# Splitting the centred image instead of the normalised one, in a group-normalised attention block with three-term float32 products

## The chip, the cores and the metric

The kernel runs on one core of one Trainium2 chip. The metric is the device time in microseconds (us) of one execution, the median of several runs. All names of engines follow the profile: PE is TensorE's matmul, DVE is VectorE, ACT is ScalarE, POOL is GpSimd, SP is the engine that issues the DMAs.

## What is computed

The input x has 2 images of 512 channels and 4096 pixels, all in float32. Cut to what matters:

```python
xn  = group_norm(x, groups=32, eps=1e-5)             # (x - mean) / std, 16 channels a group
g   = mean(softmax(xn, over pixels) * xn, over pixels)   # one number for each channel
q   = proj(proj(xn, q_w1), q_w2)                     # 512 -> 256 -> 256
k   = proj(proj([g, xn], k_w1), k_w2)                # 1024 -> 256 -> 256
v   = proj([g, xn], v_w)                             # 1024 -> 256
out = x + proj(softmax(q.T @ k / 16) @ v, o_w)       # 256 -> 512
# proj(t, w) = relu((w @ t) * gain + bias)
```

## The kernel before, in words

**Three-term products.** TensorE gets each float32 operand as a rounded high part and a low part (operand minus high part), and each product is high·high + low·high + high·low. So each operand needs two passes over its elements before TensorE can read it: one that writes the high part (`x_hi`, `h_hi`, `wq_hi`, `w_hi`), one that writes the low part (`x_lo`, `h_lo`, `wq_lo`, `w_lo`).

**Stages of an image.** An image lies in SBUF as `x_img`, in 8 blocks of 512 pixels (4 chunks of 128 channels each). (1) Statistics give `rstd` and `neg_mean` for each channel (`channel_means`, `channel_variances`, `group_variance`, `coefficients`, L1241 to L1270; two tiny matmuls average over a group). (2) The query stage goes over the 8 blocks: normalise, split, first query projection (`q1`, 24 matmuls), relu, split, second projection (`q2`, 12 matmuls), store to DRAM. Beside it the exponentials and sums of the global vector g are taken over pairs of blocks (`global_exp` on ACT, `global_sum` on DVE), and the key and value weights are multiplied by the value gain and split, a quarter of their columns for each pair (`scale_values_weights`, `kv_weights_high`, `kv_weights_low`). (3) `k1` of key block 0 and the last `q2` run, then the small products with g (L983 to L990). (4) The key stage goes over the blocks again (x is loaded again into `x_blk`) for k and v. (5) The attention stage takes 32 tiles of 128 queries over all 4096 keys. During attention of image 0 the statistics and maxima of image 1 are taken piece by piece (`piece_stats`, L1120); the last tile (`last_step` on each engine) also carries the start of image 1.

**Who does what in the query stage.** For block n, DVE normalises `x_img` into `x_blk` (`x_normalise`, L1023, 4 instructions of 128x512), ACT rounds it to `x_hi` or `x_hi_odd` (`x_high_block`, L570, one cast of 128x2048), DVE subtracts to `x_lo` or `x_lo_odd` (`x_low_block`, L1031). The parity of the block picks the pair of buffers. TensorE's order is written out by hand (L964): q1(0), q1(1), q2(0), then q1(n), q2(n-1). ACT takes the relus (`finish_q1`, `finish_q2`), DVE rounds `h_hi` (`q1_high`, L1043), POOL subtracts `h_lo` (`h_low`, L281). `h_hi` has one buffer, so `q1_high(n)` waits until q2(n-1) has read it. DVE's order in the loop (L1295 to L1305) is: normalise, two `global_sum`, low part of x, `q1_high`. `k1` of block 0 waits until all four parts of `w_lo` are there (L977).

**Softmax maxima.** `e_bias` is minus the maximum of the whole image times `rstd`, so all eight block maxima (`next_max`, L1360, for image 0) come before the first exponential.

**The start.** For image 0, DVE takes `bn_stats` of each block as it lands, then the coefficient chain with three `next_max` woven in, while POOL makes `wq_lo` (L290). For image 1 the chain's second half (`coefficients`) comes behind the last context of image 0 (L1219 to L1224).

**The key stage** (`normalise` on POOL, L271): POOL subtracts the mean from a half block of `x_blk` and multiplies by `rstd` in place, 4 instructions of 128x256 for each half.

Each engine works through its own list in order, and semaphores join the lists; where the code writes a wait, everything behind it on that engine waits too.

Of the kernel before, what the change touches and what calls it, by code (L numbers as in the profile page):

```python
# [19 lines left out]
F32 = mybir.dt.float32  # L20
# [5 lines left out]
P = 128  # L26
# [39 lines left out]
def build(nc, x, w_proj, w_glob, w_out, affine, v_affine, ident_in, group_in, out):  # L66
    with ExitStack() as ctx:
# [19 lines left out]
        e_bias = sb("e_bias", [P, NC])  # L87
        e_part = sb("e_part", [P, NC, NPAIR])
        ex_part = sb("ex_part", [P, NC, NPAIR])
# [87 lines left out]
        first_stats, first_max, x_max_done = sem("first_stats"), sem("first_max"), sem("x_max_done")  # L177
        glob_step, wv_scaled = sem("glob_step"), sem("wv_scaled")
# [9 lines left out]
        x_arrived = sem("x_arrived")  # L188

        xq_norm, xkv_norm, xh_ready, xl_ready = sem("xq_norm"), sem("xkv_norm"), sem("xh_ready"), sem("xl_ready")  # L190
# [24 lines left out]

        HALVES = (slice(0, HALF), slice(HALF, BLK))

# [38 lines left out]
        def _(pool):  # L256
# [14 lines left out]
            def normalise(b, blk, h):  # L271

                pool.wait_ge(x_in[h], b * (16 * (NBLK - 1)) + blk * 16)
                pool.sem_inc(x_arrived, 1)
                cols = slice(h * HALF, (h + 1) * HALF)
                for c in range(NC):
                    last = nc.gpsimd.tensor_scalar(x_blk[:, c, cols], x_blk[:, c, cols], neg_mean[:, c:c + 1],  # L277
                                                   rstd[:, c:c + 1], ALU.add, ALU.mult)
                last.then_inc(xkv_norm, 1)

# [7 lines left out]
            def q_weights_low(b):  # L288
                pool.wait_ge(wq_hi_done, b + 1)
                nc.gpsimd.tensor_tensor(wq_lo[:], w_raw[:, 0:NWQ], wq_hi[:].bitcast(F32), ALU.subtract)\  # L290
                    .then_inc(wq_split, 1)

            def scale_values_weights(b, pair):

                pool.wait_ge(wkv_in, b * 16 + 16)
                cols = bass.ds(pair * W_COLS, W_COLS)
                weights = w_raw[:, NWQ + WV:NWQ + WV + NC, cols]
                nc.gpsimd.tensor_tensor(weights, weights, vaff[:, 0:1, cols].broadcast_to([P, NC, W_COLS]), ALU.mult)\  # L298
                    .then_inc(wv_scaled, 1)

            def kv_weights_low(b, pair):
                cols = bass.ds(pair * W_COLS, W_COLS)
                pool.wait_ge(wkv_hi_done, b * NPAIR + pair + 1)
                nc.gpsimd.tensor_tensor(w_lo[:, :, cols], w_raw[:, NWQ:, cols], w_hi[:, :, cols].bitcast(F32),  # L304
                                        ALU.subtract).then_inc(wkv_split, 1)
# [31 lines left out]
            def last_step(b, more_images):  # L337
                pt_low((b + 1) * NT - 1, (3,), last=True)
                if more_images:
                    q_weights_low(b + 1)  # L340
                for co in range(NC):
                    add_residual(b * NBLK + NBLK - 1, co, True)

            def image(b, more_images):

                h_low(b, 0)
                with pool.Fori(1, NPAIR) as pair:
                    h_low(b, pair * 2 - 1)
                    scale_values_weights(b, pair - 1)
                    h_low(b, pair * 2)  # L350
                    kv_weights_low(b, pair - 1)
                scale_values_weights(b, NPAIR - 1)
                kv_weights_low(b, NPAIR - 1)

                with pool.Fori(0, NBLK - 1) as blk:
                    for h in range(2):
                        normalise(b, blk + 1, h)
                    h_low(b, blk + NBLK)
# [15 lines left out]
            pool.wait_ge(const_in, 64)  # L374
            q_weights_low(0)
# [184 lines left out]
        def _(act):  # L560
            def q_weights_high(b):
                act.wait_ge(wq_in, b * 16 + 16)
                nc.scalar.copy(wq_hi[:], w_raw[:, 0:NWQ]).then_inc(wq_hi_done, 1)
# [6 lines left out]
            def x_high_block(b, n, hi, parts=(slice(0, BLK),)):  # L570

                act.wait_ge(xq_norm, b * Q_STEPS + n + 1)
                act.wait_ge(q1_ready, START + results(b, n, 0) - 2 * NO)
                for part in parts:
                    nc.scalar.copy(hi[:, :, part], x_blk[:, :, part]).then_inc(xh_ready, 2 // len(parts))

            def x_high_half(b, blk, h):
                act.wait_ge(xkv_norm, b * (2 * (NBLK - 1)) + 2 * (blk - 1) + h + 1)
# [38 lines left out]
            def global_exp(b, pair, chunks):  # L617

                for c in chunks:
                    act.wait_ge(ex_done, START + (b * NPAIR + pair) * NC + c - 1)  # L620
                    nc.scalar.activation(e_img[:, c % 2], x_img[:, c, bass.ds(pair * PAIR, PAIR)], ACT.Exp,
                                         bias=e_bias[:, c:c + 1], scale=rstd[:, c:c + 1],
                                         accum_out=e_part[:, c, bass.ds(pair, 1)]).then_inc(e_done, 1)

            def kv_weights_high(b, pair):
                for co in range(2, NC):
# [800 lines left out]
```

## Time and profile before

| | us |
|---|---|
| median of 3 runs | 2004.15 (2000.42 to 2006.67) |
| the profiled execution, own time | 2003.63 |
| its span, first to last instruction | 2001.8 |
| PE busy | 1906.6 (95%) |
| DVE busy | 1206.4 (60%) |
| ACT busy | 896.9 (45%) |
| POOL busy | 897.3 (45%) |
| mean granted clock of TensorE | 0.986 of full |

The profiled execution's own time is 1.8 us above its span and 0.5 us below the median. A share of busy time here is a mean over stages: the two query stages, 45 to 148 us and 1027 to 1123 us, look different from the rest.

### The profile page before, as it was taken

How to read it: one execution, taken by the hardware profiler on the slowest of the kernel's cores; microseconds unless marked ns; L12 is line 12 of the kernel's file. 1: busy time of each engine (PE TensorE's matmuls, PEld its weight loads, DVE VectorE, ACT ScalarE, POOL GpSimd, SP SyncE). 2: the span in 40 equal slices, each digit the busy share in tenths (PEclk: the TensorE clock that was granted, in tenths of full speed). 3: DMA queues.
4: the chain of work that ended last, by engine and by line, in shares of the span. 5: the costliest groups of instructions: out<-in, count | busy, mean ns of one | idle time of the engine just before them, and what ended most of it. 6: DMA issues, size and time to landing. Idle time of an engine off the chain costs nothing.

```text
span 2001.8 us, 31229 instructions
## 1 busy us (share of the span) xinstructions
PE 1906.6 (95%) x9656; PEld 1618.6 (81%) x9656; DVE 1206.4 (60%) x2244; ACT 896.9 (45%) x1283; POOL 897.3 (45%) x516
## 2 busy tenths in 40 slices
PE   1789999999999999999988899999999999999998
PEld 0678888888888888888867788888888888888886
DVE  8976666565556565655669666655554555555552
ACT  1654444444444444444457443444444443444343
POOL 0245534444444434444444462544445453444344
PEclk9889999999999999999989999999999999999999
DMA  6022234454544545455572221444545444444443
GB/s 239 32 74 73 68 96 115 132 125 132 130 132 119 141 100 141 113 142 125 134 267 79 84 63 52 119 109 121 123 118 133 111 118 105 121 105 120 121 118 102
DMA packets 223146, 232.74 MB, mean 116 GB/s; under 512 B 21504, under 2 KB 189696, under 8 KB 223104
## 3 DMA queue, kind: packets, MB, share of 16 engines
q1 hardware_dynamic: 223104, 232.23, 43.1%
q8 instruction: 21, 0.34, 0.1%
q14 instruction: 21, 0.17, 0.0%
HBM read 72.76 MB, written 25.17 MB: 49 GB/s over the span
## 4 chain that ended last, share of the span: by engine, by line
PE 84%; issue 6%; DVE 3%; POOL 2%; DMA 2%; SPq 1%; ACT 1%; POOLq 0%; DVEq 0%; ACTq 0%
PE ps L812 50%; PE ps L881 22%; PE ps L885 12%; POOL h_lo L285 1%; DMA x_img<-in_x_dram 1%; PE ps L895 1%; POOL w_lo L304 1%; SPq L445 1%; SPq L384 1%; DVE x_blk L1027 1%; DMA w_raw<-in_w_proj_dram 0%; DVE max_part L1362 0%; POOL pt_lo L311 0%; POOL w_raw L298 0%; DMA pt_raw<-turned_first 0%
## 5 line engine op out<-in xcount | busy, mean ns | idle before, releaser
L311 POOL TENSOR_TENSOR pt_lo<-pt_raw,pt_hi 128x1024 fp32r<-128x1024 f32 x256 | 619.6, 2436 | 780.2 <-ACT pt_hi L659 779.7
L1138 DVE TENSOR_SCALAR_CACHE_REDUCE probs<-ps 128x512 f32<-128x512 f32 x512 | 350.5, 690 | 507.4 <-PE ps L812 494.8
L881 PE MATMUL ps<-v_hl,pt_hi 128*128 128x512 f32 x2048 | 519.3, 395 | 1.1 <-ACT pt_hi L659 1.1
L881 PEld LDWEIGHTS ps<-v_hl,pt_hi 128*128 128x128 f32 x2048 | 369.1, 189 | 68.8 <-ACT pt_hi L659 1.5
L659 ACT CAST pt_hi<-pt_raw 128x1024 fp32r<-128x1024 f32 x256 | 267.3, 1044 | 329.3 <-DMA pt_raw<-probs 312.9
L812 PE MATMUL ps<-k_hi,q_hi 128*128 128x512 f32 x1024 | 399.3, 390 | 0.0
L812 PE MATMUL ps<-k_lo,q_hi 128*128 128x512 f32 x1024 | 398.9, 390 | 0.0
L812 PE MATMUL ps<-k_hi,q_lo 128*128 128x512 f32 x1024 | 398.7, 389 | 0.0
L1151 DVE STREAM_TRANSPOSE probs<-probs 128x1024 f32<-128x1024 f32 x248 | 308.9, 1245 | 112.3 <-ACT probs L651 99.3
L651 ACT ACTIVATE probs<-probs,neg_max 128x1024 f32<-128x1024 f32 x256 | 292.3, 1144 | 41.3 <-DVE neg_max L1163 41.3
L885 PEld LDWEIGHTS ps<-v_hl,pt_lo 128*128 128x128 f32 x2048 | 279.7, 191 | 22.6 <-POOL pt_lo L311 2.6
L885 PE MATMUL ps<-v_hl,pt_lo 128*128 128x256 f32 x2048 | 286.4, 283 | 1.1 <-POOL pt_lo L311 1.1
L812 PEld LDWEIGHTS ps<-k_hi,q_lo 128*128 128x128 f32 x1024 | 192.2, 188 | 40.3
L812 PEld LDWEIGHTS ps<-k_hi,q_hi 128*128 128x128 f32 x1024 | 192.4, 188 | 39.6 <-DVE probs L1138 0.8
L812 PEld LDWEIGHTS ps<-k_lo,q_hi 128*128 128x128 f32 x1024 | 192.4, 188 | 38.0
L673 ACT CAST ct_hi<-ps 128x256 fp32r<-128x256 f32 x64 | 23.8, 372 | 432.2 <-PE ps L895 432.2
L285 POOL TENSOR_TENSOR h_lo<-lin,h_hi 128x512 fp32r<-128x512 f32 x60 | 81.7, 1377 | 138.2 <-DVE h_hi L1047 105.8
L277 POOL TENSOR_SCALAR x_blk<-x_blk,neg_mean,rstd 128x256 f32<-128x256 f32 x112 | 77.4, 704 | 82.3 <-DMA x_blk<-in_x_dram 82.3
L268 POOL TENSOR_TENSOR y_out<-y_out,x_res 128x512 f32<-128x512 f32 x60 | 80.5, 1350 | 35.4 <-ACT y_out L680 35.4
L1189 DVE TENSOR_TENSOR q_lo<-q_raw,q_hi 128x256 fp32r<-128x256 f32 x64 | 72.7, 1138 | 9.1 <-ACT q_hi L645 9.1
L812 PE MATMUL ps<-w_hi,x_hi 128*128 128x256 f32 x256 | 72.7, 284 | 0.0
L1027 DVE TENSOR_SCALAR x_blk<-x_img,neg_mean,rstd 128x512 f32 (+1 forms) x72 | 72.1, 1061 | 0.8 <-issue 0.5
(133 smaller groups left out, 2196.6 us busy)
## 6 DMA issues: line engine op xcount, KB each, us to landing
pt_raw<-probs SPq DMA_DIRECT2D x1000, 128.0 KB, 2.7
x_res<-in_x_dram SPq DMA_DIRECT2D x96, 256.0 KB, 3.4
x_img<-in_x_dram SPq DMA_DIRECT2D x16, 1024.0 KB, 11.7
out_dram<-y_out SPq DMA_DIRECT2D x60, 256.0 KB, 2.5
x_blk<-in_x_dram SPq DMA_DIRECT2D x28, 512.0 KB, 3.8
q_scratch<-lin SPq DMA_DIRECT2D x32, 256.0 KB, 2.0
q_raw<-q_scratch SPq DMA_DIRECT2D x64, 128.0 KB, 2.5
pt_raw<-turned_first SPq DMA_DIRECT2D x24, 128.0 KB, 2.7
```

Of the source, the lines that this page charges most:

```text
L268: nc.gpsimd.tensor_tensor(row, row, x_res[:, co % 2], ALU.add)\
L277: last = nc.gpsimd.tensor_scalar(x_blk[:, c, cols], x_blk[:, c, cols], neg_mean[:, c:c + 1], rstd[:, c:c + 1], ALU.add, ALU.mult)
L285: nc.gpsimd.tensor_tensor(h_lo[:, oc], lin[:, oc], h_hi[:, oc].bitcast(F32), ALU.subtract)\
L311: nc.gpsimd.tensor_tensor(pt_lo[:, at].rearrange("p m (a j) -> p m a j", a=NQ), pt_raw[:, c].rearrange("p a m j -> p m a j"), pt_hi[:, at] ...
L651: nc.scalar.activation(probs[:, c + 1], probs[:, c + 1], ACT.Exp, bias=neg_max[:, parity:parity + 1], accum_out=row_sums[:, parity, c:c + ...
L659: nc.scalar.copy(pt_hi[:, place(c, last)].rearrange("p m (a j) -> p m a j", a=NQ), pt_raw[:, c].rearrange("p a m j -> p m a j")).then_inc( ...
L812: last = nc.tensor.matmul(out_ap, w, m, start=(k == 0), stop=(k == n - 1))
L881: nc.tensor.matmul(bank, pt_hi[:, at, k], v_hl[:, m], start=(m == 0), stop=False)
L885: last = nc.tensor.matmul(bank[:, 0:TC], pt_lo[:, at, k], v_hl[:, m, 0:TC], start=False, stop=(m == NT - 1))
L1027: last = nc.vector.tensor_scalar(x_blk[:, c], source(c), neg_mean[:, c:c + 1], rstd[:, c:c + 1], ALU.add, ALU.mult)
L1138: nc.vector.tensor_scalar(score_cols(j), ps[:, S_BANK + j % RING_S], SCALE, None, ALU.mult, ALU.max, accum_out=blk_max[:, j:j + 1]).then_i ...
L1151: nc.vector.transpose(probs[:, c].rearrange("p (r m j) -> p r m j", r=NQ, m=KT), probs[:, c + 1].rearrange("p (m r j) -> p r m j", r=NQ, m ...
```

## The change

The identity behind it: w · ((x - mean) · rstd) = (w · rstd) · (x - mean), with `rstd` per input channel, which is the row of the weights.

- x is no longer normalised in the query stage. ACT writes the high part of x - mean straight from `x_img` for chunks 0 and 1 (2 activations of 128x512), POOL for chunks 2 and 3 (`x_high_rest`, 2 instructions of 128x512), DVE writes the low part with 4 fused instructions (add `neg_mean`, subtract the high part).
- `rstd` goes into the first-layer weights: q1's high part on ACT (4 activations), low part on DVE (4 instructions); k1's and v's rows chunk by chunk in steps 4 to 7 of the query stage, high on ACT, low on DVE (2 each a step), and k2's rows in step 7. The value gain is one POOL instruction of 128x1024 in place of 4 of 128x256. `k1(0)` now waits for 5 parts.
- `h_lo` of the query stage moves from POOL to DVE.
- The maximum in the exponent is that of the pair of blocks (`exp_bias(b, pair)`); the partial sums are rescaled at the end (`pair_exponents`, `pair_scales`, 2 more products). So the block maxima of image 0 are taken one for each step, two of them before the first step.
- `neg_mean` is written right after the group mean (`mean_known`), so the high parts of blocks 0 and 1 don't wait for `rstd`. No maximum stands in the first coefficient chain, and POOL's `q_weights_low` comes behind its high parts and covers q2's rows alone. For image 1, `coefficients` comes ahead of the last `finish_context`, ACT takes `deviation` and the high part of block 0 ahead of `ctx_part_out`, and the query weights behind `ct_high`.
- In the key stage POOL only centres (`centre`), same 4 instructions for a half, one operation each.
- The query-stage loops of ACT, DVE and POOL are written out in place of a hardware loop. TensorE's and SP's lists stay, but for the semaphores.

The diff, cut to its core:

```diff
 @block.gpsimd
...
+            def x_high_rest(b, n, block, hi):
+                pool.wait_ge(q1_ready, START + results(b, n, 0) - NO)
+                pool.sem_inc(pool_ready, 1)
+                for c in range(NC // 2, NC):
+                    last = nc.gpsimd.tensor_scalar(hi[:, c], x_img[:, c, key_cols(block)], neg_mean[:, c:c + 1], None,
+                                                   ALU.add)
+                last.then_inc(xh_half, 1)
...
             def image(b, more_images):
-                h_low(b, 0)
-                with pool.Fori(1, NPAIR) as pair:
-                    h_low(b, pair * 2 - 1)
-                    scale_values_weights(b, pair - 1)
-                    h_low(b, pair * 2)
-                    kv_weights_low(b, pair - 1)
-                scale_values_weights(b, NPAIR - 1)
-                kv_weights_low(b, NPAIR - 1)
-
+                for n in range(2, NBLK + 1):
+                    pool.wait_ge(img_ready, b * NBLK + n % NBLK + 1)
+                    x_high_rest(b, n, n % NBLK, x_hi_odd if n % 2 else x_hi)
+                    if n == 3:
+                        gain_values_weights(b)
                 with pool.Fori(0, NBLK - 1) as blk:
                     for h in range(2):
-                        normalise(b, blk + 1, h)
+                        centre(b, blk + 1, h)
                     h_low(b, blk + NBLK)
...
             pool.wait_ge(const_in, 64)
+            pool.wait_ge(img_ready, 2)
+            pool.wait_ge(mean_known, 1)
+            x_high_rest(0, 0, 0, x_hi)
+            x_high_rest(0, 1, 1, x_hi_odd)
             q_weights_low(0)
...
 @block.scalar
...
+            def x_high_block(b, n, block, hi):
+                act.wait_ge(q1_ready, START + results(b, n, 0) - NO)
+                for c in range(NC // 2):
+                    last = nc.scalar.activation(hi[:, c], x_img[:, c, key_cols(block)], ACT.Identity,
+                                                bias=neg_mean[:, c:c + 1])
+                last.then_inc(xh_ready, 2)
...
             def image(b, more_images):
...
+                for n in range(1, NBLK):
+                    pair, c = divmod(2 * n - 2, NC)
                     finish_q1(b, n - 1)
+                    act.wait_ge(img_ready, b * NBLK + (n + 1) % NBLK + 1)
+                    x_high_block(b, n + 1, (n + 1) % NBLK, x_hi if n % 2 else x_hi_odd)
+                    global_exp(b, pair, c)
+                    if n >= 2:
+                        finish_q2(b, n - 2)
+                    global_exp(b, pair, c + 1)
+                    if n >= NBLK - NC:
+                        input_weights_high(b, n - NBLK + NC)
+                    if n == NBLK - 1:
+                        keys_weights_high(b)
...
 @block.vector
...
+            def x_low_block(b, n, block, hi, lo):
                 dve.wait_ge(xl_ready, START + q_half(b, n, 0))
                 for c in range(NC):
+                    if c == 0:
+                        dve.wait_ge(xh_ready, q_half(b, n, 0) + 2)
+                    if c == NC // 2:
+                        dve.wait_ge(xh_half, b * Q_STEPS + n + 1)
+                    last = nc.vector.scalar_tensor_tensor(out=lo[:, c], in0=x_img[:, c, key_cols(block)],
+                                                          scalar=neg_mean[:, c:c + 1], in1=hi[:, c].bitcast(F32),
+                                                          op0=ALU.add, op1=ALU.subtract)
+                last.then_inc(xl_ready, 2)
...
             def image(b, more_images):
...
+                exp_bias(b, 0, more_images)
+                for n in range(1, NBLK):
+                    pair, c = divmod(2 * n - 2, NC)
                     q1_high(b, n - 1)
+                    q1_low(b, n - 1)
+                    dve.wait_ge(img_ready, b * NBLK + (n + 1) % NBLK + 1)
+                    x_low_block(b, n + 1, (n + 1) % NBLK, *((x_hi, x_lo) if n % 2 else (x_hi_odd, x_lo_odd)))
+                    if more_images and n + 1 < NBLK:
+                        block_max(n + 1)
+                    if n % 2 == 0:
+                        exp_bias(b, n // 2, more_images)
+                    global_sum(b, pair, c)
+                    global_sum(b, pair, c + 1)
+                    if n >= NBLK - NC:
+                        input_weights_low(b, n - NBLK + NC)
+                    if n == NBLK - 1:
+                        keys_weights_low(b)
+                        pair_exponents(b)
                 q1_high(b, NBLK - 1)
                 q1_low(b, NBLK - 1)
...
             channel_means(0, True)
             dve.wait_ge(const_in, 64)
-            next_max()
             channel_variances(0)
-            next_max()
             group_variance(0)
-            next_max()
             coefficients(0)
-            first_blocks(0, [lambda: None, next_max])
-            q1_high(0, 0)
-            for _ in range(NBLK - 4):
-                next_max()
...
+            x_low_block(0, 0, 0, x_hi, x_lo)
+            q_weights_low(0)
+            x_low_block(0, 1, 1, x_hi_odd, x_lo_odd)
+            block_max(0)
+            block_max(1)
```

## Rows read from the trace of the kernel before

**Rows 1.** The page, busy time of TensorE over the span

```profile
PE 1906.6 (95%) x9656; PEld 1618.6 (81%) x9656; DVE 1206.4 (60%) x2244; ACT 896.9 (45%) x1283; POOL 897.3 (45%) x516
```

**Rows 2.** The chain that ended last, one piece: start, us, what

```profile
313.48 10.91 PE ps L812 x48
```

**Rows 3.** Windows by stage: length, busy of each engine (instructions), PEclk, DMA share, GB/s

```profile
63.80:133.40 69.60, 54.21 (x216) 43.50 (x216) 67.14 (x76) 51.98 (x68) 28.83 (x20) 0.87 0.12 46
133.40:147.70 14.30, 14.27 (x62) 12.00 (x63) 5.88 (x19) 3.38 (x6) 4.30 (x8) 0.83 0.45 148
147.70:270.00 122.30, 121.33 (x711) 106.75 (x710) 80.45 (x134) 51.73 (x53) 58.07 (x65) 1.00 0.19 58
...
1035.40:1108.50 73.10, 63.14 (x252) 50.39 (x252) 69.66 (x78) 52.12 (x68) 31.52 (x22) 0.92 0.37 132
1108.50:1123.30 14.80, 14.78 (x62) 12.42 (x63) 5.86 (x19) 3.37 (x6) 4.30 (x8) 0.80 0.44 142
```

**Rows 4.** TensorE's waits, 40 to 150 us: total, times, longest

```profile
PE ps L812 <- DVE x_lo L1034: 14.1, 3, 9.3
...
PE ps L812 <- POOL w_lo L304: 4.1, 1, 4.1
```

**Rows 5.** Timeline of DVE, query stage of image 0, one block

```profile
81.11 5.04 DVE L1027 TENSOR_SCALAR x_blk<-x_img,neg_mean,rstd 128x512 f32 x4
86.07 1.21 DVE L1115 SCALAR_TENSOR_TENSOR e_img<-e_img,x_img 128x1024 f32<-128x1024 f32 x1
...
88.36 2.28 DVE L1034 TENSOR_TENSOR x_lo<-x_blk,x_hi 128x2048 fp32r<-128x2048 f32 x1
90.56 0.74 DVE L1047 CAST h_hi<-lin 128x512 fp32r<-128x512 f32 x2
91.23 4.27 DVE L1027 TENSOR_SCALAR x_blk<-x_img,neg_mean,rstd 128x512 f32 x4
```

**Rows 6.** Timeline of POOL over the same block

```profile
80.85 2.85 POOL L285 TENSOR_TENSOR h_lo<-lin,h_hi 128x512 fp32r<-128x512 f32 x2 [6.57 <-DVE h_hi L1047]
83.66 1.75 POOL L304 TENSOR_TENSOR w_lo<-w_raw,w_hi  x1
```

**Rows 7.** Single lines of the kernel: duration ns min/median/max, first and last start

```profile
L1089 DVE SCALAR_TENSOR_TENSOR v_hl<-v_tmp,v_hl x32: 677/692/694, 154.5 to 1230.1; 128x512 f32 x28, 128x512 fp32r<-128x512 f32 x4
...
L1362 DVE TENSOR_REDUCE max_part<-x_img x8: 2277/2279/2283, 28.8 to 60.6; 128x4 f32<-128x2048 f32 x8
...
L277 POOL TENSOR_SCALAR x_blk<-x_blk,neg_mean,rstd x112: 545/555/1359, 140.7 to 1209.5; 128x256 f32<-128x256 f32 x112
```

**Rows 8.** Timeline, start of image 0, four engines

```profile
30.25 3.42 POOL L290 TENSOR_TENSOR wq_lo<-w_raw,wq_hi 128x1536 fp32r<-128x1536 f32 x1 [29.80 <-ACT wq_hi L563]
...
31.21 2.47 DVE L1254 TENSOR_TENSOR small<-mean_var,mean_g 128x4 f32<-128x4 f32 x1
33.72 0.16 DVE L1255 TENSOR_TENSOR small<-small 128x4 f32<-128x4 f32 x1
...
39.53 1.92 DVE L1027 TENSOR_SCALAR x_blk<-x_img,neg_mean,rstd 128x512 f32<-128x512 f32 x4
...
45.02 0.76 PE L812 MATMUL ps<-x_hi,wq_hi 128*128 128x512 f32 x1 [10.30 <-issue]
...
46.44 0.63 PE L812 MATMUL ps<-x_hi,wq_hi 128*128 128x512 f32 x1
...
46.87 0.63 PE L812 MATMUL ps<-x_hi,wq_lo 128*128 128x512 f32 x1
```

**Rows 9.** Timeline, image 0 to image 1, ACT and PE

```profile
1014.31 1.11 PE L885 MATMUL ps<-v_hl,pt_lo 128*128 128x256 f32 x8
...
1016.88 0.46 ACT L666 ACTIVATE ctx_part<-ps,row_inv 128x256 f32<-128x256 f32 x1
...
1027.12 0.40 PE L812 MATMUL ps<-x_hi,wq_hi 128*128 128x512 f32 x1
...
1035.40 0.50 PE L812 MATMUL ps<-x_hi_odd,wq_hi 128*128 128x512 f32 x1 [2.65 <-DVE x_lo_odd L1034]
```

More of the change, by code:

```diff
@@ L269, in add_residual @@
                     .then_inc(y_ready, 1)
[L271 to L279, printed above, removed]
             def h_low(b, n):
@@ new lines, in gain_values_weights, with centre @@
+                weights = w_raw[:, NWQ + WV:NWQ + WV + NC]
+                nc.gpsimd.tensor_tensor(weights, weights, vaff[:, 0:1].broadcast_to([P, NC, TC]), ALU.mult)\
+                    .then_inc(wv_gain, 1)
+            def centre(b, blk, h):
+                pool.wait_ge(x_in[h], b * (16 * (NBLK - 1)) + blk * 16)
+                pool.sem_inc(pool_ready, 1)
+                cols = slice(h * HALF, (h + 1) * HALF)
+                for c in range(NC):
+                    last = nc.gpsimd.tensor_scalar(x_blk[:, c, cols], x_blk[:, c, cols], neg_mean[:, c:c + 1], None,
+                                                   ALU.add)
+                last.then_inc(xkv_centred, 1)
@@ L560, in _, with q2_weights_high, q1_weights_high @@
         def _(act):
-            def q_weights_high(b):
+            def q2_weights_high(b):
                 act.wait_ge(wq_in, b * 16 + 16)
-                nc.scalar.copy(wq_hi[:], w_raw[:, 0:NWQ]).then_inc(wq_hi_done, 1)
+                nc.scalar.copy(wq_hi[:, WQ2:], w_raw[:, WQ2:NWQ]).then_inc(wq2_hi_done, 1)
+            def q1_weights_high(b):
+                act.wait_ge(coef_ready, b + 1)
+                for c in range(NC):
+                    nc.scalar.activation(wq_hi[:, WQ1 + c], w_raw[:, WQ1 + c], ACT.Copy, scale=rstd[:, c:c + 1])\
+                        .then_inc(wq_hi_done, 1)
             def deviation(b):
@@ L1041, in x_low_half, with q_weights_low @@
                                         ALU.subtract).then_inc(xl_ready, 1)
+            def q_weights_low(b):
+                for c in range(NC):
+                    dve.wait_ge(wq_hi_done, b * NC + c + 1)
+                    nc.vector.scalar_tensor_tensor(out=wq_lo[:, WQ1 + c], in0=w_raw[:, WQ1 + c],
+                                                   scalar=rstd[:, c:c + 1], in1=wq_hi[:, WQ1 + c].bitcast(F32),
+                                                   op0=ALU.mult, op1=ALU.subtract).then_inc(wq_split, 1)
             def q1_high(b, n):
@@ L1321, in image @@
+                glob(b, 11, nc.vector.tensor_tensor(small[:, 4], small[:, 4], mean_g[:], ALU.subtract))
+                glob(b, 12, nc.vector.scalar_tensor_tensor(out=g_vec[:], in0=small[:, 4], scalar=1.0 / HW,
+                                                           in1=rstd[:], op0=ALU.mult, op1=ALU.mult))
                 for c in range(NC):
@@ L1355, in image @@
                 last_step(b, more_images)
-            maxima = iter(range(NBLK))
-            def next_max():
-                n = next(maxima)
-                nc.vector.tensor_reduce(max_part[:, :, n], x_img[:, :, key_cols(n)], AX.X, ALU.max)\
-                    .then_inc(first_max, 1)
             for n in range(NBLK):
```

255 lines of the change are left out of this document (119 added, 136 removed).

## The prediction, made before the changed kernel was run

> **What bounds the kernel now.** I read the page first: PE is busy in 95% of the span [rows 1], so what is left to gain is short and has a place. The windows by stage say where. Key and attention stages have no gap: PE 121.33 of 122.3 us between 147.7 and 270 us [rows 3], and nothing there gets shorter. The query stage does have one: 54.21 of 69.6 us in image 0 and 63.14 of 73.1 in image 1, while DVE is busy for 67.14 and 69.66. So DVE is the bound there, and PE's waits name its low part of x and, at the end, POOL's last part of the key weights, 4.1 us [rows 4].
>
> The timeline of DVE shows the period: the normalising instructions start at 81.11 and at 91.23, 10.1 us for a block, and four of them take 5.04 and 4.27 us [rows 5]; with POOL idle the same four took 1.92 [rows 8]. The excess, 2.3 to 3.1 us a block, coincides with POOL at work [rows 6]. TensorE's own need is 36 matmuls a block at 10.91 / 48 = 0.227 us [rows 2], 8.2 us. So 1.9 us a block is the most that a faster DVE can give before PE is the bound.
>
> **The steady query stage.** DVE's new list for a block, counted start to start (an instruction overlaps the one behind it by 0.08 us: 86.07 to 88.36 for two of 1.21 and their reads [rows 5]):
> - two `h_hi` casts 0.67 (90.56 to 91.23 [rows 5]);
> - two `h_lo`, moved from POOL, two-input instructions of 128x512 as the 0.69 in [rows 7], 1.2;
> - four fused low parts of 128x512 at 0.69 [rows 7], less overlap, 2.4. The ends are 2.28 (one instruction for the whole block [rows 5]) and 2.77 (no overlap); I take 2.4, the same form and size;
> - two `global_sum` 2.3 [rows 5];
> - `exp_bias` every second block, two 4-element instructions of 0.16 [rows 8] and a wait, 0.2 a block;
> - in steps 4 to 7 two low parts of weights, 128x256: between 0.16 and 0.69, 0.35 each, 0.7;
> - in image 0 only, a block maximum, 2.28 [rows 7], 2.2.
>
> The normalising (4.3 to 5.0) is gone. That makes 9.0 us a block in image 0 (9.7 from step 4, 8.7 in step 7, which has no maximum but k2's rows and the exponents), and 6.8 (7.5) in image 1, before POOL is asked.
>
> POOL's list shrinks to two `tensor_scalar` of 128x512 a block. One of 128x256 takes 0.55 [rows 7]; the double is 0.55 to 1.1, I take 1.0, so 2.0 us a block, against 4.6 before [rows 6]. How much of it lands on DVE is the unknown. The first coefficient chain shows that it can: a 4-element `tensor_tensor` with both inputs in SBUF took 2.47 us and ended with POOL's 3.42 us instruction, the next took 0.16 [rows 8]. In the new list every `h_lo`, low part, weight part and `global_sum` is of that kind. Bounds: 0 (POOL runs in DVE's gaps or under a maximum) and 2.0 (both instructions block). Rows 5 against rows 6 had 2.3 to 3.1 of 4.6 land, a bit over half; I take 1.0 a block.
>
> The Trainium skill, SBUF — State Buffer, "Who interferes with whom", speaks against the change here: a DVE instruction with two SBUF inputs and a GpSimd instruction that reads SBUF exclude each other for the whole instruction, where a reduction does not. By that rule the fused low parts are no better neighbours than the old ones, and the sum moves toward the upper bound, my rival C; rows 8 agree.
>
> ACT was busy 51.98 of 69.6 us [rows 3]; a cast of 128x2048 becomes two of 128x512, the weights come to some 0.9 a block in the last four. It stays below 8 us a block. Cost nothing, cover: DVE or PE. SP's DMAs are the same; x blocks land long before.
>
> **Image 0, start.** The three maxima leave the chain, and POOL's 3.42 us instruction moves behind it; but four POOL instructions of 1.0 (high parts of blocks 0 and 1) start at the group mean, about 30 us, and the chain has six two-input instructions that each may meet one. Without any of it `rstd` is there at 33, with all of it at 37; I take 35.7. Then low part of block 0 (2.4) and four weight parts (1.4): q1(0) starts at 39.5 and not 45.0 [rows 8] (ends 37 and 41). q1(0) ends near 47 (half of it at the low clock, as now: 46.44 to 46.87 is 0.43 us a matmul against 0.227), q1(1) at 52.4. DVE meanwhile takes low part 1, two maxima and `exp_bias`, to 47.3, then step 1 (relu, 1.9 of `h`, 2.4, 2.2, 2.3, one wait on POOL) to 57. Steps 2 to 7 are 2 x 10.0 + 3 x 10.7 + 9.7 = 61.8: 118.8, and `k1` starts there instead of 133.4. `k1` and the last q2 are 36 matmuls, 8.2 us, the products with g 3.5, and 1 us for a clock that is not yet full: 131.5 against 147.7 [rows 3]. **Minus 16.**
>
> **Image 1.** The last context product of image 0 ends at 1014.31 + 1.11 = 1015.4, but `ctx_part` starts at 1016.88 [rows 9], behind the square root's table load, which now comes early: 1.4 us. So q1(0) starts at 1025.7, not 1027.1. The wait before q1(1), 2.65 us [rows 9], goes, as the high part of block 1 no longer waits for a normalised block. From there PE is the bound (8.2 against 7.8 and 8.5 with POOL's 1.0): 8 x 8.2 + 5.45 + 3.5 = 74.5, plus 0.5 for each of the last four steps and 1.5 before `k1`: 1103.7 against 1123.3. **Minus 20.** The new order adds a wait for image 1's first block on ACT, with `ctx_part_out` behind it, and on POOL, with `add_residual` behind it. A block that lands after 1015 would hold TensorE's last transposes and give the 1.4 us back; I take nothing, since both blocks are issued ahead of the query weights.
>
> **The key stage.** One operation for two in POOL's instruction, PE 121.33 of 122.3: nothing. Late next: PE itself.
>
> **Sum.** 2003.6 (the profiled execution; 1.8 above its span, 0.5 below the median) - 16 - 20 = 1967.6; on the median about the same, **1967 us**. A difference under 0.3% (6 us) counts as no change.
>
> **The rivals.**
> - **B, POOL costs DVE nothing.** Then `rstd` at 33, steps of 9.0/9.7/8.7, `k1` of image 0 at 109, its g products at 121 (-27), image 1 -22: 1955. For: reductions cover POOL in image 0. Against: rows 8.
> - **C, POOL's 2.0 us land in full.** Image 0 another 1.0 for each of 7 steps, image 1 above 8.2 from step 4, 9.5 a step, +3 us: 1978. For: rows 8, and DVE waits for `xh_half` if POOL lost the race. Against: half in rows 5 and 6.
> - **D, the new activation functions reload a table** between Identity and Exp, two loads a block. One load is 1.3 us; ACT's 7.5 us a block become 10.1, as long as now; only the starts gain: 1997, within or just beyond no change. Against: relu and Exp alternate now with no load between.
> - **E, a bound I did not see** (exponentials late, the weights before `k1`, POOL's residuals before image 1's blocks) takes half the gain: 1987.
> - **F, the other side: TensorE's clock in image 0.** DVE-bound steps leave PE idle 1 to 2 us a block. The granted clock was 0.87 of full in that stage [rows 3] with such waits, and at the lower of its two levels, 1.2 GHz, a matmul takes 0.43 us [rows 8], so a block 15.4 us. It begins to cost where PE's 8.2 us stretch past DVE's 10, and it outweighs both gains (5 at the start, 20 in image 1) from 25 / 7 = 3.6 us over today's 10.1, 13.7 us a block, three matmuls in four at the low level. Fully low in image 0: 7 x (15.4 - 10.1) = +37, start -5, image 1 -20: **2016 us.** For: waits of the same size. Against: 0.87 and 0.92 with the old waits, which were longer.
>
> **How the numbers follow.** Forecast 0.50 (its own range 1961 to 1974), B 0.15, C 0.22, D 0.03, E 0.05, F 0.05. The range must leave out at most 0.2: 1955 to 1985 takes the forecast, most of B and all of C. Faster is forecast, B, C and E, 0.92; same is D, 0.03; slower is F, 0.05.
>
> **What the changed profile would show.** Right: DVE at 10 us a block in image 0 and PE without waits over 1 us in image 1; first q1 at 39 to 40; `k1` of image 0 at 118 to 119; key and attention stages alike to 0.2 us. Locks in force: low parts of x with a maximum near 1.7 and not 0.69. B is told by low parts all at 0.69, F by matmuls of 0.63 duration through the query stage, D by table loads in it. The prediction is wrong if PE's waits in the query stage are as long as before, or if the time went out of the attention stage.

## The result: a gain a fifth of the forecast

The changed kernel's median is 1997.7 us (1994.2 to 1999.4, 8 runs), that of the kernel before beside it on the same chip 2004.5 (2000.1 to 2006.7, 8 runs): a ratio of 0.9971, 95% interval 0.9962 to 0.9981. That is 6.8 us faster, a third of a per cent, where 37 us were forecast. The profiled execution took 1996.98 us, its span is 1995.2.

The table cuts both profiled executions at four events of TensorE, as start times in the timelines (us): the first q1 matmul, `k1` of block 0, the end of the products with g, and the first score matmul of the attention stage.

| | q1(0) | k1(0) | g end | scores | q1(0)' | k1(0)' | g end' | scores' | span |
|---|---|---|---|---|---|---|---|---|---|
| before | 45.02 | 133.43 | 147.66 | 255.75 | 1027.12 | 1108.52 | 1123.26 | 1231.22 | 2001.8 |
| after | 39.58 | 119.59 | 131.57 | 250.70 | 1021.81 | 1090.16 | 1103.71 | 1223.57 | 1995.2 |
| predicted | 39.5 | 118.8 | 131.5 | | 1025.7 | | 1103.7 | | |

(A prime marks image 1; its predicted times take only image 1's own changes into account, so lengths between events are the fair comparison there.) By lengths, after less before: up to the products with g in image 0, -16.1; key stage of image 0 (g end to scores), 108.1 to 119.1, **+11.0**; attention of image 0 up to q1(0)', 771.4 to 771.1, -0.3; query stage of image 1 up to g end', 96.1 to 81.9, -14.2; key stage of image 1, 108.0 to 119.9, **+11.9**; the rest +1.0. The sum is -6.6. So the query stages gave some 30 us of the 36 forecast for them and for the seam between the images, and the key stages, which I had counted at nothing, took 23 back.

The windows by stage of the changed kernel, in the columns of [rows 3], are the same cuts (59.0 is taken inside the query stage, behind the start):

```profile
59.00:119.60 60.60, 49.60 (x200) 37.27 (x198) 60.39 (x95) 41.29 (x67) 21.05 (x10) 0.97 0.14 52
119.60:131.60 12.00, 12.00 (x62) 10.36 (x63) 7.00 (x23) 3.05 (x6) 6.36 (x7) 1.00 0.54 176
131.60:250.70 119.10, 110.24 (x648) 96.50 (x647) 80.80 (x112) 46.95 (x47) 74.21 (x66) 0.99 0.20 60
1021.80:1090.20 68.40, 63.79 (x277) 51.53 (x277) 65.28 (x106) 53.85 (x85) 43.00 (x19) 1.00 0.46 158
1090.20:1103.70 13.50, 13.50 (x62) 11.41 (x63) 6.81 (x23) 3.02 (x6) 7.41 (x8) 0.87 0.47 155
1103.70:1223.60 119.90, 110.27 (x650) 96.67 (x649) 80.86 (x112) 47.08 (x47) 76.33 (x64) 0.99 0.20 59
```

Read the third and the last row first. TensorE is busy 110.2 of 119.1 us, where it had no gap before, and POOL's busy time in a key stage is 74 to 76 us. TensorE's waits between 130 and 290 us name POOL:

```profile
PE ps L844 <- POOL h_lo L275: 6.0, 5, 2.3
PE ps L844 <- DVE x_lo L1071: 2.9, 4, 1.0
```

and the page has the cause in the group of POOL's centring, followed here by the kernel's line with the minimum, median and maximum of one instruction:

```profile
L297 POOL TENSOR_SCALAR x_blk<-x_blk,neg_mean 128x256 f32<-128x256 f32 x112 | 116.9, 1061 | 85.0 <-DMA x_blk<-in_x_dram 85.0
```

```profile
L297 POOL TENSOR_SCALAR x_blk<-x_blk,neg_mean x112: 916/924/1725, 125.2 to 1202.1; 128x256 f32<-128x256 f32 x112
L306 POOL TENSOR_SCALAR x_hi<-x_img,neg_mean x20: 1564/1897/3303, 30.6 to 1079.2; 128x512 fp32r<-128x512 f32 x20
```

An instruction that does one operation has a median of 0.924 us; the one that did two, on the same 128x256 elements, had 0.555 [rows 7]. The work was halved and the time went up by two thirds. What that does in the key stage is seen in the timeline of POOL:

```profile
174.70 7.82 POOL L297 TENSOR_SCALAR x_blk<-x_blk,neg_mean 128x256 f32<-128x256 f32 x8 [5.80 <-DMA x_blk<-in_x_dram]
182.49 2.72 POOL L275 TENSOR_TENSOR h_lo<-lin,h_hi 128x512 fp32r<-128x512 f32 x2
190.34 7.79 POOL L297 TENSOR_SCALAR x_blk<-x_blk,neg_mean 128x256 f32<-128x256 f32 x8 [5.13 <-DMA x_blk<-in_x_dram]
198.10 2.72 POOL L275 TENSOR_TENSOR h_lo<-lin,h_hi 128x512 fp32r<-128x512 f32 x2
206.04 6.79 POOL L297 TENSOR_SCALAR x_blk<-x_blk,neg_mean 128x256 f32<-128x256 f32 x6 [5.21 <-DMA x_blk<-in_x_dram]
```

A block now comes every 15.7 us (174.70, 190.34, 206.04). POOL is idle for 5 us of each, and still its instruction stretches the period, because the buffer `x_blk` closes a loop: load, centre, split, and only then the next load. The timeline of DVE has the link between:

```profile
197.80 0.69 DVE L1117 TENSOR_TENSOR v_tmp<-ps,v_bias 128x512 f32<-128x512 f32 x1 [1.72 <-PE ps L844]
198.63 1.04 DVE L1123 TENSOR_SCALAR v_hl<-v_tmp 128x512 f32 x1
199.60 2.30 DVE L1071 TENSOR_TENSOR x_lo<-x_blk,x_hi 128x1024 fp32r<-128x1024 f32 x1
```

The low part of the half block runs from 199.60 to 201.90, the load follows, 3.76 us from 202.09, and POOL starts at 206.04. The split in this loop waits for more than the centring. DVE waited 1.72 us for TensorE ahead of `v_tmp`, and TensorE waits for `h_lo`, which stands behind the centring in POOL's list.

There is a second way from POOL's instruction to the period. Pushed back by the longer centring, `h_lo` (198.10 to 200.82) now lies beside the low part, which takes 2.30 us. The group of the low part in the key stage of image 0, in the kernel before and in the changed one (busy, mean ns):

```profile
L1040 DVE TENSOR_TENSOR x_lo<-x_blk,x_hi 128x1024 fp32r<-128x1024 f32 x14 | 17.0, 1216 | 0.1
```

```profile
L1071 DVE TENSOR_TENSOR x_lo<-x_blk,x_hi 128x1024 fp32r<-128x1024 f32 x14 | 22.5, 1605 | 0.0
```

The size of the loss can be read, its division between the two ways cannot. In the kernel before, POOL's normalising of two successive blocks started 14.1 us apart (172.86 and 186.95) and took 5.96; now it is 15.7 and 7.8. Of 1.8 us more in POOL's work 1.6 came out in the period, so some 0.2 us was absorbed, and 1.6 us for each of seven blocks is 11.2 us a key stage, which is what went missing.

### The profile page after: what moved, and what is told of

Same layout as the page of the kernel before. It is cut to its first block, busy times and chain, and to the rows that moved or that the text cites. A ratio compares the mean times of both kernels' runs of the same rounds, so it can differ in the third digit from the quotient of the medians.

```text
span 1995.2 us, 30987 instructions
## 1 busy us (share of the span) xinstructions
PE 1905.1 (95%) x9656; PEld 1613.9 (81%) x9656; DVE 1206.4 (60%) x2300; ACT 891.2 (45%) x1319; POOL 955.9 (48%) x510
## 4 chain that ended last, share of the span: by engine, by line
PE 81%; DVE 7%; DMA 3%; POOL 3%; issue 3%; SPq 2%; ACT 1%; POOLq 0%; DVEq 0%; ACTq 0%
PE ps L844 46%; PE ps L913 22%; PE ps L917 12%; POOL x_blk L297 2%; DMA x_img<-in_x_dram 1%; DVE e_img L1153 1%; DVE x_lo L1063 1%; DMA x_blk<-in_x_dram 1%; POOL h_lo L275 1%; DVE x_lo_odd L1063 1%; SPq L395 1%; SPq L456 1%; PE ps L927 1%; DVE x_lo L1071 1%; DVE max_part L1322 1%
## 5 line engine op out<-in xcount | busy, mean ns | idle before, releaser
L297 POOL TENSOR_SCALAR x_blk<-x_blk,neg_mean 128x256 f32<-128x256 f32 x112 | 116.9, 1061 | 85.0 <-DMA x_blk<-in_x_dram 85.0
L844 PE MATMUL ps<-w_lo,x_hi 128*128 128x256 f32 x256 | 72.4, 283 | 0.0
L844 PE MATMUL ps<-w_hi,x_lo 128*128 128x256 f32 x256 | 72.4, 283 | 0.0
```

Source lines behind the costliest of these rows:

```text
L844: last = nc.tensor.matmul(out_ap, w, m, start=(k == 0), stop=(k == n - 1))
```

## The experiments

Ratios are to the kernel before, run on the same chip beside each, with the 95% interval; "one run" has none. Events as above.

| | median us | ratio | k1(0) | key stage | key stage' |
|---|---|---|---|---|---|
| before | 2004.5 | 1 | 133.43 | 108.1 | 108.0 |
| after | 1997.7 | 0.9971 [0.9962, 0.9981] | 119.59 | 119.1 | 119.9 |
| e1_centre_two | 1971.5 | 0.9848 [0.9831, 0.9864] | 119.71 | 108.0 | 107.9 |
| e2_all_two | 1969.1 | 0.9831 [0.9814, 0.9847] | 117.78 | 108.0 | 107.9 |
| e3_before_one_op | 2028.4 | 1.0125 [1.0108, 1.0141] | 134.04 | 120.1 | 118.2 |
| e4_centre_imm | 1976.3 | one run | 121.03 | 107.9 | 107.9 |
| e5_all_imm | 1972.7 | 0.9835 [0.9819, 0.9851] | 119.71 | 107.9 | 107.9 |
| e6_act_high | 1964.4 | 0.9800 [0.9784, 0.9817] | 114.42 | 108.2 | 108.4 |
| e7_pool_three | 1977.4 | one run | 119.88 | 107.9 | 108.0 |
| e8_start_order | 1968.2 | 0.9817 [0.9800, 0.9833] | 116.21 | 108.0 | 107.9 |
| e9_between | 2010.3 | 1.0032 [1.0018, 1.0046] | 121.39 | 125.0 | 126.2 |
| e10_h_on_pool | 1976.1 | 0.9859 [0.9842, 0.9875] | 120.27 | 108.3 | 109.0 |

**e1_centre_two.** The changed kernel with the two-operation form in the key stage: a column `ones` of 1.0, set once, multiplies behind the add, so the result is the same.

```diff
+        ones = sb("ones", [P, 1])
...
                     last = nc.gpsimd.tensor_scalar(x_blk[:, c, cols], x_blk[:, c, cols], neg_mean[:, c:c + 1],
-                                                   None, ALU.add)
+                                                   ones[:, 0:1], ALU.add, ALU.mult)
```

> Changed kernel, only the key stage's centring written with two operations (add neg_mean, multiply by a column of ones, which changes no value). Theory T (GpSimd's one-operation tensor_scalar is the slow form, and its 0.92 us for 128x256 made the key stage POOL-bound): the instruction falls to 0.55 us, each key stage returns from 119 and 120 us to 108, and the time falls by about 23 us, to 1975. Rival L (the instruction is long because it waits for VectorE's locks): its minimum stays at 0.9 us and the time at 1998. Rival M (the key stage is late for another reason, as the x_blk load or the order on POOL): 0.55 us an instruction but key stages still near 119.

The line of the centring and POOL's timeline in this kernel:

```profile
L299 POOL TENSOR_SCALAR x_blk<-x_blk,neg_mean,ones x112: 545/554/1355, 125.3 to 1177.0; 128x256 f32<-128x256 f32 x112
```

```profile
184.85 5.58 POOL L299 TENSOR_SCALAR x_blk<-x_blk,neg_mean,ones 128x256 f32<-128x256 f32 x8 [5.79 <-DMA x_blk<-in_x_dram]
190.40 2.71 POOL L277 TENSOR_TENSOR h_lo<-lin,h_hi 128x512 fp32r<-128x512 f32 x2
198.92 5.59 POOL L299 TENSOR_SCALAR x_blk<-x_blk,neg_mean,ones 128x256 f32<-128x256 f32 x8 [5.80 <-DMA x_blk<-in_x_dram]
```

An idle multiplication by one takes the instruction back to 0.554 us and the period to 14.07, and the span falls by 27.0 us to 1968.2: 23.1 of it in the two key stages, 0.5 in image 1's query stage, and 1.5 and 2.1 in what follows each key stage, where nothing was edited; why those two moved is not shown.

**e3_before_one_op.** The same cause put into the kernel before. It leaves out the multiplication of the key stage's x by `rstd`; its time is read as that of the same list of instructions with another form.

```diff
                     last = nc.gpsimd.tensor_scalar(x_blk[:, c, cols], x_blk[:, c, cols], neg_mean[:, c:c + 1],
-                                                   rstd[:, c:c + 1], ALU.add, ALU.mult)
+                                                   None, ALU.add)
```

> Kernel before, with the key stage's normalising cut to its first operation; the multiplication by rstd is left out there, so keys and values of blocks 1 to 7 come from x - mean. Theory T: POOL's instruction goes from 0.55 to 0.92 us and the kernel loses 22 to 24 us, to 2027, with nothing of the rest of the change in it. Rival L and M: within 3 us of 2004.

```profile
L277 POOL TENSOR_SCALAR x_blk<-x_blk,neg_mean 128x256 f32<-128x256 f32 x112 | 116.1, 1054 | 67.9 <-DMA x_blk<-in_x_dram 67.9
```

The mean is 1.054 us and the kernel 1.25% slower, 25 us, of which the two key stages carry 12.0 and 10.2. From both directions the form of one instruction is worth 22 to 23 us in the key stages, whatever else differs between the kernels.

**e2_all_two.** The same form in `x_high_rest` too, on top of e1.

```diff
                 for c in range(NC // 2, NC):
-                    last = nc.gpsimd.tensor_scalar(hi[:, c], x_img[:, c, key_cols(block)], neg_mean[:, c:c + 1], None,
-                                                   ALU.add)
+                    last = nc.gpsimd.tensor_scalar(hi[:, c], x_img[:, c, key_cols(block)], neg_mean[:, c:c + 1],
+                                                   ones[:, 0:1], ALU.add, ALU.mult)
```

> As e1_centre_two, and the high parts of x in the query stage (128x512, one operation, 1.57 us at least) also with a multiplication by ones. Theory T: they fall to about 1.05 us, VectorE loses less to POOL in each query step, 0.3 to 0.6 us a block in image 0, and the total lies 3 to 8 us under e1, 1967 to 1972. Rival L: no change against e1.

The shortest high part of 128x512 falls from 1.564 to 0.76 us, `k1` starts 1.9 us earlier, and of that 1.1 us is left in the span; the intervals of e1 and e2 overlap, so the 3 to 8 us expected did not come. The form matters less here than in the key stage: what reaches the time is only what POOL's work adds to DVE's instructions, and the means of the low parts between 59 and 118 us fall from 0.844 and 0.901 us in e1 to 0.805 and 0.829.

**e4_centre_imm** and **e5_all_imm.** A constant in place of the column, in the key stage (e4) and in both places (e5).

```diff
-                                                   None, ALU.add)
+                                                   1.0, ALU.add, ALU.mult)
```

> As e1_centre_two, but the second operation multiplies by the constant 1.0 in the instruction and not by a column in SBUF. If the number of operations decides, 0.55 us as e1; if it is that both scalars are of one kind (both columns), 0.92 us or more, and the key stage stays at 119.

> Both one-operation forms of GpSimd given a multiplication by the constant 1.0 (column and constant). The single look of e4 had 0.48 us for 128x256, less than the 0.55 of two columns, and yet 1976 us. Theory T: what counts is the length of the instruction, so this is as fast as e2_all_two or faster, 1966 to 1970. Rival: the mixed form costs something elsewhere, and the total stays near 1976.

```profile
L297 POOL TENSOR_SCALAR x_blk<-x_blk,neg_mean x112: 472/481/1284, 126.5 to 1181.0; 128x256 f32<-128x256 f32 x112
```

The line is e4's: 0.481 us, the shortest form. It bought nothing, as the key stage was already TensorE's own, and e5 came out above the 1966 to 1970 us expected. Both lost some 3 us from `k1` to the end of the products with g in image 0, 14.6 and 14.8 us for the 12.0 of e1 and e2, with a granted clock of 0.79 in e5's stretch (1.00 in e2's). The constant is not shown to be the reason: e9 below keeps the changed kernel's form, has no constant, and shows 14.8 us at 0.80 there. Why the clock falls in one kernel and not in another stays open.

**e9_between.** If the slow instruction only held up `h_lo` by its place in POOL's list, another order would mend it: the changed kernel, its slow form kept, with `h_lo` between the two halves.

```diff
                 with pool.Fori(0, NBLK - 1) as blk:
-                    for h in range(2):
-                        centre(b, blk + 1, h)
+                    centre(b, blk + 1, 0)
                     h_low(b, blk + NBLK)
+                    centre(b, blk + 1, 1)
```

> Changed kernel with GpSimd's slow one-operation centring kept, but in the key stage the low parts of h stand between the two half blocks and not behind both. Theory Q (the key stage loses because h_lo waits in GpSimd's queue behind 8 instructions of 0.92 us): TensorE's waits on h_lo go, and the key stages fall from 119 and 120 us to 110 to 114; total 1978 to 1990. Rival (the loop from load to centring to the next load is itself longer than 14 us): TensorE waits on the low part of x instead, key stages stay at 119 to 122, total 1997 or more.

TensorE's waits between 130 and 260 us, and POOL's timeline:

```profile
PE ps L844 <- DVE x_lo L1071: 14.1, 7, 4.2
```

```profile
182.93 4.70 POOL L297 TENSOR_SCALAR x_blk<-x_blk,neg_mean 128x256 f32<-128x256 f32 x4 [1.91 <-DMA x_blk<-in_x_dram]
187.99 1.29 POOL L275 TENSOR_TENSOR h_lo<-lin,h_hi 128x512 fp32r<-128x512 f32 x1 [0.36 <-DVE h_hi L1097]
190.57 1.29 POOL L275 TENSOR_TENSOR h_lo<-lin,h_hi 128x512 fp32r<-128x512 f32 x1 [1.29 <-DVE h_hi L1097]
191.84 5.05 POOL L297 TENSOR_SCALAR x_blk<-x_blk,neg_mean 128x256 f32<-128x256 f32 x4
198.74 4.77 POOL L297 TENSOR_SCALAR x_blk<-x_blk,neg_mean 128x256 f32<-128x256 f32 x4 [1.85 <-DMA x_blk<-in_x_dram]
```

The waits on `h_lo` are gone, and those on the low part of x are 14.1 us: the second half now comes late, and the period is 15.8 to 15.9 us. The key stages, 125.0 and 126.2 us, are longer than the 119 to 122 that the rival expected. The group of the low part in the same window shows more:

```profile
L1071 DVE TENSOR_TENSOR x_lo<-x_blk,x_hi 128x1024 fp32r<-128x1024 f32 x14 | 17.1, 1222 | 14.3 <-ACT x_hi L600 14.3
```

No instruction is stretched any more, 1.222 us as in the kernel before, and still the stage is slow: DVE now sits idle 14.3 us for the high part, which ACT can only take from a centred half block. So neither the place of `h_lo` nor its meeting with the low part is needed for the loss. With the slow form the loop is too long in either order, and the kernel is slower than before.

**e6_act_high.** With e2's form, is the rest of POOL's work in the query stage better on ACT? ACT writes all four high parts of a block, POOL none.

```diff
@@ x_high_rest (POOL) @@
-                for c in range(NC // 2, NC):
-                    last = nc.gpsimd.tensor_scalar(hi[:, c], x_img[:, c, key_cols(block)], neg_mean[:, c:c + 1],
-                                                   ones[:, 0:1], ALU.add, ALU.mult)
-                last.then_inc(xh_half, 1)
+                pool.sem_inc(xh_half, 1)
@@ x_high_block (ACT) @@
-                for c in range(NC // 2):
+                for c in range(NC):
@@ x_low_block (DVE) @@
-                    if c == NC // 2:
-                        dve.wait_ge(xh_half, b * Q_STEPS + n + 1)
```

> As e2_all_two, but ScalarE writes the high parts of all four chunks and GpSimd none in the query stage. Theory of the forecast (GpSimd's two instructions cost VectorE about 1 us a block through the shared access to SBUF, and image 0 is VectorE-bound): VectorE's four low parts fall from 3.1 to 2.6 us, k1 of image 0 comes 3 to 6 us earlier than 117.8. ScalarE gets 1.3 us more a block, 8.3 to 8.9 in the last four, so image 1 may lose 2 to 4 us. Sum within 3 us of e2. Rival (the locks cost nothing, the low parts wait for data): k1 of image 0 unmoved or later.

Groups of DVE between 59 and 118 us with the forms kept apart (busy, mean ns), e2's and then e6's:

```profile
L1067 DVE SCALAR_TENSOR_TENSOR x_lo<-x_img,neg_mean,x_hi 128x512 fp32r<-128x512 f32 x12 | 8.9, 805 | 0.0
```

```profile
L1062 DVE SCALAR_TENSOR_TENSOR x_lo<-x_img,neg_mean,x_hi 128x512 fp32r<-128x512 f32 x12 | 8.2, 746 | 0.0
L1090 DVE TENSOR_TENSOR h_lo<-lin,h_hi 128x512 fp32r<-128x512 f32 x13 | 8.4, 685 | 0.0
```

With POOL idle in this stage a low part takes 0.746 us instead of 0.805 (0.846 and 0.902 in the changed kernel, for `x_lo` and `x_lo_odd`), `k1` starts at 114.42, and ACT, busy 50.1 of 59 us, still hides it all. Image 1 was expected to lose 2 to 4 us and won 3.7: from q1(0)' to the end of the products with g it takes 77.1 us, in e2 80.7. This is the fastest kernel of the study, 40 us under the kernel before.

**e7_pool_three.** The other direction: POOL takes three of four high parts.

```diff
@@ x_high_rest (POOL) @@
-                for c in range(NC // 2, NC):
+                for c in range(1, NC):
@@ x_high_block (ACT) @@
-                for c in range(NC // 2):
+                for c in range(1):
@@ x_low_block (DVE) @@
-                    if c == NC // 2:
+                    if c == 1:
```

> As e2_all_two, with three chunks of four on GpSimd and one on ScalarE: one GpSimd instruction of 0.76 us more a block. Locks: VectorE's step in image 0 is 0.4 to 0.8 us longer, k1 of image 0 at 120 to 122 and not 117.8. If GpSimd's work costs VectorE nothing: within 0.5 us of 117.8.

One more POOL instruction a block delays `k1` by 2.1 us (just under the 120 to 122 us expected), the low parts have means of 0.834 and 0.868 (0.805 and 0.829 in e2), and the single run took 1977.4 us. Zero, two and three chunks on POOL: `k1` at 114.42, 117.78, 119.88.

**e8_start_order.** From e2: POOL holds block 1's high part until ACT has the query weights, and DVE takes the first maximum ahead of block 1's low part.

```diff
             x_high_rest(0, 0, 0, x_hi)
+            pool.wait_ge(wq_split, NC)
             x_high_rest(0, 1, 1, x_hi_odd)
@@ DVE's list @@
-            x_low_block(0, 1, 1, x_hi_odd, x_lo_odd)
             block_max(0)
+            x_low_block(0, 1, 1, x_hi_odd, x_lo_odd)
```

> As e2_all_two; in the start of image 0 GpSimd's high part of block 1 waits until the low parts of q1's weights are written, and one block maximum goes ahead of the low part of block 1. If GpSimd's instructions between 33 and 37 us stretch VectorE's low part and weights (3.6 and 2.7 us in the changed kernel for 2.5 and 1.5 alone), q1(0) starts at 37.5 to 38.5 and not 39.2, and the total gains 0 to 1.5 us, as VectorE's maxima then set the first step; otherwise q1(0) stays at 39.2.

With POOL's instruction out of the way the low part of block 0 takes 2.74 us instead of 3.72 in e2. q1(0) starts at 37.29 instead of 39.17 us, `k1` at 116.21 instead of 117.78, and the products with g end at 129.78 in both. The 1.6 us were given back behind `k1`: the same matmuls took 13.6 us at a granted clock of 0.87 where e2 had 12.0 at 1.00. Against e2 that leaves no difference in the median.

**e10_h_on_pool.** From e6: was it right to move `h_lo` to DVE? POOL takes back that of blocks 0 to 6.

```diff
@@ POOL's list @@
                     x_high_rest(b, n, n % NBLK, x_hi_odd if n % 2 else x_hi)
+                    h_low(b, n - 2)
@@ DVE's list @@
                     q1_high(b, n - 1)
-                    q1_low(b, n - 1)
```

> As e6_act_high (no high part of x on GpSimd), but the low parts of h of query blocks 0 to 6 are back on GpSimd, as in the kernel before. VectorE loses 1.2 us of work a block and gets GpSimd's 2.6 us as neighbour. Theory (locks land at about half, and the low part comes later by 1.3 us): no gain, k1 of image 0 between 113 and 117 (e6: 114.4), total 1962 to 1969. Rival (moving h_lo to VectorE was itself a loss): k1 of image 0 under 111 and total under 1960.

Timelines of DVE and of POOL at the same moment, and one of TensorE's waits between 30 and 170 us:

```profile
90.09 4.76 DVE L1063 SCALAR_TENSOR_TENSOR x_lo<-x_img,neg_mean,x_hi 128x512 fp32r<-128x512 f32 x4
```

```profile
89.92 3.07 POOL L277 TENSOR_TENSOR h_lo<-lin,h_hi 128x512 fp32r<-128x512 f32 x2 [7.97 <-DVE h_hi L1086]
```

```profile
PE ps L846 <- POOL h_lo L277: 10.5, 5, 2.5
```

It is 12 us slower than e6, worse than expected (`k1` at 120.27 and not 113 to 117). DVE's four low parts take 4.76 us beside POOL's two `h_lo`, against 2.74 for four in e6: 2.0 us land on DVE, more than the 1.3 that DVE needs to do the two `h_lo` itself, and TensorE waits for POOL on top. POOL loses as well: its two take 3.07 us, and two of the shortest, 1.284, are 2.57. The 2.0 of DVE and the 0.5 of POOL together are about the whole of POOL's work. This is the rule of the Trainium skill, SBUF — State Buffer, "Who interferes with whom", that a DVE instruction with two SBUF inputs and a GpSimd instruction that reads SBUF shut each other out; the trace agrees.

## Why the prediction missed

**The step that failed** is the key stage, "One operation for two in POOL's instruction, PE 121.33 of 122.3: nothing." It held two assumptions. The first was that fewer operations cost no more; the form measured 0.924 us for 0.555. The second was that a stage in which TensorE has no gap has room for a POOL that is busy half the time. It absorbed some 0.2 us a block of the 1.8 added, since load, centring and split share a buffer. A row of the kernel before hinted at it: all of POOL's idle time ahead of the centring was a wait for the load, which the code issues only when the half block before it has been split.

```profile
L277 POOL TENSOR_SCALAR x_blk<-x_blk,neg_mean,rstd 128x256 f32<-128x256 f32 x112 | 77.4, 704 | 82.3 <-DMA x_blk<-in_x_dram 82.3
```

The term is +23 us, in place of 0.

**The start** came out right, 39.58 for 39.5 us, by two errors that cancel. The chain was shorter than I took it: POOL's first high part began only at 30.60, and of the six two-input instructions one was stretched. The split behind it was longer, as POOL's high part of block 1 lay beside it:

```profile
32.22 0.62 DVE L1316 TENSOR_TENSOR small<-small 128x4 f32<-128x4 f32 x1
...
33.28 3.61 DVE L1063 SCALAR_TENSOR_TENSOR x_lo<-x_img,neg_mean,x_hi 128x512 fp32r<-128x512 f32 x4
33.69 3.54 POOL L306 TENSOR_SCALAR x_hi_odd<-x_img,neg_mean 128x512 fp32r<-128x512 f32 x2
...
36.81 2.71 DVE L1078 SCALAR_TENSOR_TENSOR wq_lo<-w_raw,rstd,wq_hi 128x256 fp32r<-128x256 f32 x4
```

`rstd` was there at 33.25 and not 35.7; low part and weights took 6.3 us and not 3.8.

**The steady query stage of image 0** came out within a microsecond: `k1` at 119.59 for 118.8, the end at 131.57 for 131.5, -16.1 for -16. That the end fits better than `k1` is luck: the 1 us for a clock that is not yet full did not come, as the granted clock was 1.00 from `k1` on. One block of DVE's list answers to [rows 5]:

```profile
79.05 0.75 DVE L1086 CAST h_hi<-lin 128x512 fp32r<-128x512 f32 x2
79.72 1.28 DVE L1091 TENSOR_TENSOR h_lo<-lin,h_hi 128x512 fp32r<-128x512 f32 x2
80.93 3.52 DVE L1063 SCALAR_TENSOR_TENSOR x_lo_odd<-x_img,neg_mean,x_hi_odd 128x512 fp32r<-128x512 f32 x4
84.37 2.27 DVE L1322 TENSOR_REDUCE max_part<-x_img 128x4 f32<-128x2048 f32 x1
...
89.24 0.88 DVE L1160 SCALAR_TENSOR_TENSOR w_lo<-w_raw,rstd,w_hi 128x256 fp32r<-128x256 f32 x2
90.04 0.76 DVE L1086 CAST h_hi<-lin 128x512 fp32r<-128x512 f32 x2
```

From cast to cast 11.0 us, for 10.7. The low parts take 3.52: I had 2.4 plus POOL's 1.0. Two terms were sized wrong, POOL's own instruction, 1.564 us for the 1.0 taken (the same slow form), and the low part alone, 2.74 for 2.4.

**Image 1.** From q1(0)' to the end of the products with g I forecast 78.0 us and measured 81.9 (81.4 in e1), so the term was 4 us too good. About half of it lies ahead of `k1`, 68.35 us for some 66.2. The forecast allowed TensorE 1.5 us ahead of `k1` and no other wait over 1 us; it waited 2.1 us for `w_lo` and 1.6 for a relu. The windows show DVE at 65.28 of 68.4 us: DVE was still near the bound where I had TensorE as the bound. The other half lies from `k1` on, 13.5 us for some 11.7, at a granted clock of 0.87 (12.0 us at 1.00 in e2). The 1.4 us at the seam did come: `ctx_part` is now released by TensorE itself and no longer by what stands ahead of it on ACT as in [rows 9], and from the end of the last context product to q1(0)' it is 9.9 us, for 11.7 before. That the stretch from scores to q1(0)' became only 0.3 us shorter is due to the attention stage ahead of it, which took 1.6 us more here and none more in e1; why is open.

```profile
1010.82 1.11 PE L917 MATMUL ps<-v_hl,pt_lo 128*128 128x256 f32 x8
```

```profile
1009.40 1.34 ACT L591 ACTIVATE x_hi<-x_img,neg_mean 128x512 fp32r<-128x512 f32 x2
1011.96 0.47 ACT L695 ACTIVATE ctx_part<-ps,row_inv 128x256 f32<-128x256 f32 x1 [1.22 <-PE ps L917]
```

**The rivals.** B (POOL costs nothing) and C (it lands in full) were both wrong for this kernel's mix. 0.8 us of POOL's time landed on the low parts of the block above. Over the stage, the means of this kernel less those of e6, where POOL is idle, give 0.5 us a block on the four low parts, 0.3 on the two `global_sum` and 0.1 on the two `h_lo`, 0.9 in all. The 1.0 forecast was half of 2.0 us; what landed was less than a third of POOL's 3.1 (twice 1.564), so that term came out by luck. The `global_sum` here and in e6, between 59 and 118 us:

```profile
L1153 DVE SCALAR_TENSOR_TENSOR e_img<-e_img,x_img 128x1024 f32<-128x1024 f32 x13 | 17.6, 1387 | 0.0
```

```profile
L1152 DVE SCALAR_TENSOR_TENSOR e_img<-e_img,x_img 128x1024 f32<-128x1024 f32 x14 | 16.5, 1220 | 0.0
```

D did not come: no table load stands between the activations of a step. F did not: the granted clock was 0.97 in image 0's query stage, higher than before [rows 3], with TensorE busy 49.60 of 60.60 us. E, a bound I did not see that takes half the gain, is what happened in kind, but it took 23 of 37 us, in a stage where none of my examples lay. (Half of the 36 us summed is 1985.6, not the 1987 written there.)

**What stays open.** Why GpSimd's form with one operation is slower than one with two is not shown by any run, only that it is. In the key stage, how much of the loss is the length of the loop and how much the stretched low part is not separated. The lower clock behind `k1` in e4, e5, e8 and e9 was not followed up. Nor was a version of e6 with a second buffer for the loaded block tried, which would take the loop's buffer out of play.

## What to carry to other kernels

Taking an operation out of an instruction is a new instruction: look for its duration in a trace, and where none has it, bound its cost from above too, also where the engine is idle for a third of the time. An engine's idle time is slack only if what ends it does not depend on that engine; where it waits for a load into a buffer that it helps to free, add up the loop and compare it with the period. And with two engines sharing an access, the price of a helper's instruction is what it adds to the busy engine: here moving `h_lo` to the fuller engine and the high parts to the one outside the contention were both gains.

## What the runs showed of the hardware

GpSimd's `tensor_scalar` on float32, 128x256, with the median of 112 instructions: add of a column alone, 0.924 us; add of a column and multiplication by a column, 0.554; add of a column and multiplication by a constant, 0.481. On 128x512 the shortest were 1.564, 0.76 and 0.69 us. The first is the form with the least to do, and takes 1.7 to 2.3 times as long as the others. The gap grows with the size: from 256 to 512 elements the shortest instruction grows by 0.65 us with one operation (0.916 to 1.564), and by 0.22 us with two (0.545 to 0.762 with columns, 0.472 to 0.692 with the constant). Read as a line through two sizes, an estimate, that is a cost for each element three times as high, beside a fixed part of about 0.3 us in all three; the smaller size was written in place and the larger one to another tile in the rounded type, which no run separates.
